# Four batches of the shared feed-forward moved ahead of the expert slots, with a ring for the split weights and two buffers in the last norm

## The chip, the cores and the metric

The kernel runs on one core of a Trainium2 chip. The metric is device time in microseconds (us) of one execution; for the kernel before, the median of 3 runs is 815.3 us (815.09 to 816.34). Differences of 0.2% (1.6 us) are about what repeated runs can tell from nothing. The engines named are TensorE (PE; PEld is its weight load), VectorE (DVE), ScalarE (ACT), GpSimd (POOL) and SyncE (SP, whose queue starts most DMAs).

## The reference, cut to what matters

The input `x` has 16 batches of 512 tokens with 128 channels. Two residual blocks follow one another: a recurrent mixer, and a feed-forward block that adds a routed mixture of 8 experts (two for each token) to a shared part that all tokens pass.

```python
x = x + layernorm(attn(layernorm(x)))        # mixer: r, k, v projections, a scan, Wo
x = x + layernorm(ffn(layernorm(x)))

# ffn, with E = 8, K = 2, D = 128, F = 512, NS = 8 shared experts of F / NS
logits = flat @ gate_W.T
top_v, top_i = top_k(softmax(logits), K)     # gates
g = silu(einsum('td,edf->etf', flat, w1_e));  u = einsum('td,edf->etf', flat, w3_e)
routed = einsum('te,etd->td', gates, einsum('etf,efd->etd', g * u, w2_e))
shared = einsum('nbsf,nfd->bsd', silu(h @ w1_s) * (h @ w3_s), w2_s) / 8
return 0.5 * shared + 0.5 * routed
```

## The kernel before, in words

Every engine has its own instruction list, written out by hand, and they are tied by semaphores. An engine takes its instructions strictly in order, so a wait holds up all that stands behind it. The helper `pipeline` calls a function for each t and puts work of neighbouring batches side by side; with `head=NB` all steps are written out, otherwise the middle ones are a loop on the engine. `Own` counts an engine's own instructions, since an engine also waits for its own results. Four stages follow one another:

1. **Mixer and routing**, t = 0 to 20 (`step` of each engine). In step t the first norm and the transposes belong to batch t-1, the projections to t-2, the scan and `Wo` to t-3, the residual and next norm to t-4, and the routing to t-5. POOL then scatters the rows of batch t-6 with 8 indirect DMAs (L532) into `xs_rows`, sorted by expert, and needs `idx` (L1145) for it. PE's part of the routing is the gate logits (L834) and the prefix sums (L862 to L866), without which VectorE can't finish `idx`. ACT works on the exponentials (L664), the transposed batch `xfT` (L655) and the normed batch `xf` (L626). `xfT` is also written to DRAM for the shared part. The expert weights are split into a high and a low half (`w13h`, `w13l`) two at a time in steps 4 to 12 (`splits`), kept whole in SBUF, and written to an image in DRAM by `image_w13` in step 12.
2. **The first shared batch and the table.** In the last step and behind it, PE computes shared batch 0: four chunks, each with `shared_up` (6 matmuls of 512 columns) and `shared_down` (4 matmuls in the program, 8 in the trace). ACT applies Silu to a chunk (L637) and VectorE multiplies (`hidden`, L996). VectorE weaves these into the slot table (L1211 to L1238). SP writes padding rows (L426) and, once all scatters have landed, loads the rows of slot 0.
3. **71 expert slots** (`tile`): PE L892, L909 and `up`; ACT L717, L726, L733; VectorE L1248, L1258; POOL scatters the results (L583) and fetches weights (L563).
4. **The remaining 15 shared batches, the sum with the routed rows, and the last norm**: `shared` of ACT and PE, `combine` of VectorE, `last_norm` of POOL, `carry` of SP. In step t of `combine`, VectorE does the four `hidden` of batch m = t-1, adds shared and routed parts and takes the statistics of batch b = t-2 (L1296, L1303, L1329), and adds the residual of batch r = t-3 (L1320). Between them POOL computes the inverse deviation (L513, L515), and ACT scales (L752). `veps2`, `nmean2`, `rstd2`, `nbias2` and `fn` have one buffer each, so L1334 waits for L752 of the batch before.

In this stage the results of `shared_down` stay in PSUM (`ps_sh`, two banks) until L1296 reads them, which is why a shared batch and its combination are two steps apart at most:

```python
ps_fg, ps_fu, ps_sh = bank[0:2], bank[2:4], bank[5:7]
...
    wait(dve, fn_ready, b)
    v.tensor_scalar(veps2[:, :], mv2[:, :, 1], EPS, None, ALU.add).then_inc(shared_used, 1)
```

## Time and profile before

| what | value |
|---|---|
| median of 3 runs | 815.3 us |
| the profiled execution's own time | 817.34 us |
| its span, first to last instruction | 815.4 us |
| PE, PEld, DVE, ACT, POOL busy | 83%, 71%, 59%, 45%, 56% |
| mean granted TensorE clock | 0.924 |
| DMA moved | 105.54 MB |

The busy shares are means over four unlike stages, so they are read by stretch. The granted clock is 1.0 at the full 2.4 GHz and 0.5 at 1.2 GHz. In a row of the timeline stand the start in us, the time in us, engine, line, operation, output and inputs, the count of merged instructions, and in brackets how long the engine had been idle before it and what released it. A matmul row of PE whose count is 8 or more has been merged. SPq is SP's queue.

### The profile page before, as it was taken

What the parts mean: (1) busy time and instruction counts of PE and PEld (TensorE: products, weight loads), DVE (VectorE), ACT (ScalarE), POOL (GpSimd) and SP (SyncE); (2) the same over time, 40 slices, a digit from 0 to 9 for tenths busy, and PEclk for the clock granted to TensorE, in tenths of its full rate; (3) what the DMA queues carried; (4) which work ended last, traced back from release to release, by engine and by line L of the source; (5) the groups of instructions that cost most, each with busy time, mean ns of one, the idle gap of its engine ahead of it and who ended that gap; (6) DMA issues with size and microseconds to landing.
All of it is one profiled execution on the core that took longest, in us unless ns stands there. A gap on an engine that the chain in (4) does not pass through costs nothing.

```text
span 815.4 us, 16099 instructions
## 1 busy us (share of the span) xinstructions
PE 675.7 (83%) x4587; PEld 577.4 (71%) x4587; DVE 483.2 (59%) x1683; ACT 370.2 (45%) x954; POOL 454.4 (56%) x483
## 2 busy tenths in 40 slices
PE   5686556678655559999899899999899989999992
PEld 2343323344334459999899899999899978888881
DVE  5999697897885524444444444444444435666663
ACT  4664546666533214444344344444344425544452
POOL 3247878878887715666555556666565542222321
PEclk9998778988875759999999999999999999999997
DMA  9124412293112382224886862122712123334331
GB/s 272 50 97 144 155 36 79 85 383 127 56 67 81 119 290 61 53 58 146 282 299 237 303 238 56 52 56 75 275 54 54 45 79 112 121 103 115 108 108 42
DMA packets 82237, 105.54 MB, mean 129 GB/s; under 512 B 16247, under 2 KB 66187, under 8 KB 78746
## 3 DMA queue, kind: packets, MB, share of 16 engines
q1 hardware_dynamic: 63040, 51.58, 20.7%
q0 software_dynamic: 19136, 53.56, 19.1%
q8 instruction: 12, 0.20, 0.1%
q14 instruction: 23, 0.19, 0.1%
q10 hardware_dynamic: 26, 0.01, 0.0%
HBM read 126.78 MB, written 38.99 MB: 203 GB/s over the span
## 4 chain that ended last, share of the span: by engine, by line
PE 51%; POOL 17%; issue 11%; DVE 9%; DMA 9%; ACT 2%; SPq 0%; POOLq 0%; ACTq 0%; DVEq 0%
PE bank L892 13%; POOL xs_rows L532 11%; PE bank L789 10%; PE bank L790 10%; PE bank L791 9%; PE bank L806 6%; DMA w13h<-expert_weights,wcol 5%; POOL rstd L513 3%; DMA w13l<-expert_weights,wcol 2%; PE bank L909 2%; POOL rstd L548 1%; POOL ys_rows L583 1%; DVE st L951 1%; PE bank L815 1%; PE bank L816 1%
## 5 line engine op out<-in xcount | busy, mean ns | idle before, releaser
L583 POOL DMA_INDIRECT ys_rows<-raw,yrow x142 | 141.5, 997 | 133.4 <-ACT raw L733 106.6
L532 POOL DMA_INDIRECT xs_rows<-xf,idx x128 | 136.7, 1068 | 41.4 <-issue 37.9
L717 ACT ACTIVATE xT<-bank 128x512 f32<-128x512 f32 x142 | 85.1, 599 | 76.4 <-PE bank L791 72.1
L733 ACT ACTIVATE raw<-bank,ygate 128x128 f32<-128x128 f32 x142 | 44.4, 364 | 114.4 <-PE bank L892 114.4
L1248 DVE TENSOR_TENSOR th<-bank,xT 128x512 f32<-128x512 f32 x72 | 49.8, 692 | 78.3 <-PE bank L791 78.0
L1248 DVE TENSOR_TENSOR ekcnt<-bank,xT 128x512 f32<-128x512 f32 x70 | 48.4, 691 | 78.7 <-PE bank L791 78.4
L789 PE MATMUL bank<-xsTh,w13h 128*128 128x256 f32 x288 | 86.4, 300 | 9.2 <-DMA w13h<-expert_weights,wcol 8.1
L513 POOL TENSOR_TENSOR rstd<-veps,mhalf 128x4 f32<-128x4 f32 (+2 forms) x39 | 48.5, 1243 | 73.4 <-DVE nmean L1335 54.2
L789 PE MATMUL bank<-xsTh,w13l 128*128 128x256 f32 x280 | 82.4, 294 | 2.9 <-DMA w13l<-expert_weights,wcol 2.7
L790 PE MATMUL bank<-xsTl,w13h 128*128 128x256 f32 x288 | 82.7, 287 | 0.0
L791 PE MATMUL bank<-xsTh,w13h 128*128 128x256 f32 x288 | 82.6, 287 | 0.0
L790 PE MATMUL bank<-xsTl,w13l 128*128 128x256 f32 x280 | 79.0, 282 | 0.0
L791 PE MATMUL bank<-xsTh,w13l 128*128 128x256 f32 x280 | 78.7, 281 | 0.0
L996 DVE TENSOR_TENSOR enk<-bank,ek 128x512 f32<-128x512 f32 x64 | 44.3, 692 | 56.3 <-ACT ek L637 49.3
L806 PEld LDWEIGHTS bank<-w2s,enk 128*128 128x128 f32 x512 | 67.1, 193 | 12.2 <-DVE enk L996 7.2
L815 PE MATMUL bank<-xT,mix_w 128*128 128x512 f32 x96 | 60.7, 718 | 16.0 <-ACT xT L687 16.0
L806 PE MATMUL bank<-w2s,enk 128*128 128x128 f32 x512 | 68.9, 278 | 4.2 <-DVE enk L996 4.0
L637 ACT ACTIVATE ek<-bank 128x512 f32<-128x512 f32 x64 | 37.9, 592 | 61.2 <-PE bank L791 58.6
L789 PEld LDWEIGHTS bank<-xsTh,w13h 128*128 128x128 f32 x288 | 55.8, 194 | 11.0 <-issue 8.4
L816 PE MATMUL bank<-xT,mix_w 128*128 128x512 f32 x96 | 58.7, 699 | 0.0
L789 PE MATMUL bank<-fxTh,sh_l 128*128 128x512 f32 x128 | 56.7, 443 | 0.9 <-issue 0.9
L791 PEld LDWEIGHTS bank<-xsTh,w13h 128*128 128x128 f32 x288 | 56.2, 195 | 0.0
(173 smaller groups left out, 1660.0 us busy)
## 6 DMA issues: line engine op xcount, KB each, us to landing
xf<-xs_rows SPq DMA_DIRECT2D x71, 132.0 KB, 2.2
stage<-ys_rows SPq DMA_DIRECT2D x16, 512.0 KB, 4.3
x_all<-in_L_attn_x_dram SPq DMA_DIRECT2D x16, 256.0 KB, 5.2
stage<-in_L_ffn_w_e_dram SPq DMA_DIRECT2D x4, 1024.0 KB, 8.5
xfT_batches<-xfT SPq DMA_DIRECT2D x16, 256.0 KB, 2.0
expert_weights<-w13h SPq DMA_DIRECT2D x1, 4096.0 KB, 14.6
expert_weights<-w13l SPq DMA_DIRECT2D x1, 4096.0 KB, 26.8
xfT<-xfT_batches SPq DMA_DIRECT2D x16, 256.0 KB, 2.6
```

Source lines behind the costliest of these rows:

```text
L513: me.did(g.tensor_tensor(rs, ve, mhalf[:, 0:width], ALU.pow))
L532: pool.indirect_dma_start(xs_d[:, :], bass.IndirectOffsetOnAxis(ap=idx[:, q, k * J + j:k * J + j + 1], axis=0), xf[:, q, j, :], None).then ...
L583: pool.indirect_dma_start(ys_d[:, :], bass.IndirectOffsetOnAxis(ap=yrow[:, at, j:j + 1], axis=0), ys[:, at % 2, j * D:(j + 1) * D], None, ...
L717: s.activation(sg[n], ps_g[n][:, :], ACT.Silu).then_inc(silu_ready, 1)
L789: p.matmul(dst, ll, rh, start=True, stop=False)
L790: p.matmul(dst, lh, rl, start=False, stop=False)
L791: return p.matmul(dst, lh, rh, start=False, stop=True)
L806: last = p.matmul(ps_sh[q][:, j * P:(j + 1) * P], fh[:, c % 2, j * P:(j + 1) * P], w2s[:, c, :], start=(c == 0 and j == 0), stop=(c == C - ...
L815: p.matmul(dst[:, :], mix_w[:, n, 0, :], xT[:, par, 2:T + 2], start=True, stop=False)
L816: return p.matmul(dst[:, :], mix_w[:, n, 1, :], xT[:, par, 1:T + 1], start=False, stop=True)
L892: last = p.matmul(ps_y[par][:, j * D:(j + 1) * D], hT[par][:, c, j * P:(j + 1) * P], wbuf[at][:, 4 * F + c * D:4 * F + (c + 1) * D].bitcas ...
L1248: v.tensor_tensor(hT[par][:, n * C // 2:(n + 1) * C // 2, :].rearrange("p c s -> p (c s)"), ps_u[n][:, :], sg[n], ALU.mult).then_inc(h_rea ...
```

## The change

- **Four shared batches instead of one come ahead of the slots** (`EARLY = 4`). With chunks numbered i = 4 b + c, PE does up 0 and 1 in step 18, behind the `Wo` matmuls and ahead of the routing sums; down 0, up 2, down 1, up 3 in step 19, again between the logits and the sums; down 2, up 4, down 3, up 5 in step 20; the rest behind the last step. Before its first slot it waits until the fourth result is saved. ACT does Silu 0 and 1 at the end of step 18, 2 and 3 in step 19, 4 and 5 in step 20, the rest behind. VectorE does hidden 0 and 1 in step 19, 2 and 3 in step 20, 4 and 5 ahead of the table, 6 and 7 in it, and 8 to 15 behind it.
- **Results are kept in SBUF.** ACT copies each finished `ps_sh` bank into `shs`, a ring of 6 batches (`keep`). `shared_down` waits for that copy, VectorE's sum reads `shs`, and the last stage runs shared batch m = t+3 beside the combination of batch t-2.
- **`fxT` gets a buffer of its own** (it was `xfT`), so shared batches can be loaded while the mixer still writes `xfT`. PSUM banks are exchanged: `xfT` 1 to 5, `v` 4, 5 to 1, 4, `ps_sh` 5, 6 to 4, 6.
- **The split weights use a ring** of 4 x 2560 columns in place of two whole arrays. The image is written in four pairs of DMAs of 1 MB in steps 6, 8, 10 and 12 instead of one pair of 4 MB in step 12. ACT waits for the first two pairs before it overwrites their ring places in steps 8 and 10.
- **In the last norm** `veps2`, `nmean2`, `rstd2`, `nbias2` and `fn` have two buffers; L1334's counterpart waits for the batch two before, and the residual sum stands behind the statistics.
- The loops of the last stage on SP, ACT, PE and DVE are written out.

```diff
-    EARLY, EARLY_SPLIT = 1, 2
+    EARLY, KEPT = 4, 6
...
-        w13h = sb("w13h", [P, E, 2, F], F32R)
-        w13l = sb("w13l", [P, E, 2, F], F32R)
+        wb = sb("wb", [P, WB, WROW], F32R)
...
-        fxT = xfT
+        fxT = sb("fxT", [P, 2, T])
+        shs = sb("shs", [P, KEPT, T])
...
-            def image_w13():
-                sp.wait_ge(hi_ready, 2 * E)
-                sp.wait_ge(lo_ready, 2 * E)
-                for n, flat in enumerate((flat_h, flat_l)):
-                    sp.dma_start(wimg_d[:, 2 * F * n:2 * F * (n + 1)].rearrange("(e p) f -> p e f", p=P),
-                                 flat.bitcast(F32).rearrange("p (e f) -> p e f", e=E)).then_inc(split_out, 16)
+            def image_w13(group):
+
+                sp.wait_ge(hi_ready, E // 2 * (group + 1))
+                sp.wait_ge(lo_ready, E // 2 * (group + 1))
+                rows = slice(group % 2 * (E // 2) * P, (group % 2 + 1) * (E // 2) * P)
+                for low in range(2):
+                    cols = slice((2 * low + group // 2) * F, (2 * low + group // 2 + 1) * F)
+                    sp.dma_start(wimg_d[rows, cols].rearrange("(e p) f -> p e f", p=P),
+                                 ring_part(group, low).bitcast(F32).rearrange("p (e f) -> p e f", f=F))\
+                      .then_inc(split_out[group % 2], 16)
...
+            def load_f(n):
+
+                sp.wait_ge(xfT_out[n % 2], 16 * (n // 2 + 1))
+                wait(sp, fxT_ready, n - 1)
+                sp.dma_start(fxT[:, n % 2, :], xfT_d[n * P:(n + 1) * P, :]).then_inc(f_in[n % 2], 16)
...
+            for n in range(2, 4):
+                load_f(n)
             sp.wait_ge(pads_ready, 1)
...
+            for n in range(4, EARLY + 2):
+                load_f(n)
             sp.wait_ge(table_ready, 1)
...
-                    wait(sp, shared_used, b - 1)
+                    wait(sp, own["acc"], (b - 2) * (J + 2) + 1)
...
+            def keep(b):
+
+                act.wait_ge(down_done, C * (b + 1))
+                wait(act, combined, b - KEPT + 1)
+                s.activation(shs[:, b % KEPT, :], ps_sh[b % 2][:, :], ACT.Copy).then_inc(saved, 1)
+
+            def early_silu(i):
+
+                silu(i // C, i % C)
+                if i >= C and i % C == 1:
+                    keep(i // C - 1)
+                if i % C == 0 and i >= C or i == 1:
+                    split_f((i + C - 1) // C + (i > 1))
...
+                    for i in range(2 * (t - NB - 2), 2 * (t - NB - 1)):
+                        early_silu(i)
...
-                    wait(pe, shared_used, b - 1)
+                    wait(pe, saved, b - 1)
...
+                if t == NB + 2:
                     pe.wait_ge(lo_ready, 2 * E + 2)
                     pe.wait_ge(exps_ready, NB)
-                    pe.wait_ge(fxT_ready, 1)
-                    shared_up(0, 0, 0)
+                    pe.wait_ge(xT_ready, NB)
+                    for i in range(2):
+                        up_of(i)
+                if t > NB + 2:
...
+                    for i in range(2 * (t - NB - 3), 2 * (t - NB - 2)):
+                        down_of(i)
+                        up_of(i + 2)
...
+            for i in range(4, C * EARLY):
+                down_of(i)
+                if i + 2 < C * EARLY:
+                    up_of(i + 2)
+            pe.wait_ge(saved, EARLY)
...
-                m, b, r = t - 1, t - 2, t - 3
+                m, b, r = t - 1 + EARLY, t - 2, t - 3
...
-                                                ps_sh[par].rearrange("p (j d) -> p j d", d=D), ALU.add))
+                                                shs[:, b % KEPT, :].rearrange("p (j d) -> p j d", d=D), ALU.add))
...
-                    wait(dve, fn_ready, b)
-                    v.tensor_scalar(veps2[:, :], mv2[:, :, 1], EPS, None, ALU.add).then_inc(shared_used, 1)
+                    wait(dve, fn_ready, b - 1)
+                    v.tensor_scalar(veps2[:, par, :], mv2[:, :, 1], EPS, None, ALU.add).then_inc(combined, 1)
```

How the order moves, at three places. First ACT's list in steps 18 to 20, before (`expl` is the routing exponential, L626 the norm `xf`, `ek` is Silu's output, `fxTh` the high half of a shared batch):

```order
L699 ACTIVATE an<-bank,rstd 128x128 x3
L655 ACTIVATE xfT<-bank 128x512 [waits xfT_psum,xfT_out_even,logits_psum]
L664 ACTIVATE expl<-ldiff 128x32 [waits ldiff_ready]
L626 ACTIVATE xf<-x_all,nbias,rstd 128x128 [waits scattered3,ln3_rstd]
L626 ACTIVATE xf<-x_all,nbias,rstd 128x128 x3
L632 ACTIVATE fxTh<-xfT 128x512 [waits f_in_even]
L655 ACTIVATE xfT<-bank 128x512 [waits xfT_psum,xfT_out_odd,logits_psum]
L664 ACTIVATE expl<-ldiff 128x32 [waits ldiff_ready]
L637 ACT_TABLE_LOAD [waits fgu_psum,v_psum]
L637 ACTIVATE ek<-bank 128x512 [waits y_ready]
```

The same place now:

```order
L723 ACTIVATE an<-bank,rstd 128x128 x3
L647 ACT_TABLE_LOAD [waits fgu_psum,v_psum]
L647 ACTIVATE ek<-bank 128x512 [waits y_ready]
L647 ACTIVATE ek<-bank 128x512 [waits fgu_psum]
L642 ACTIVATE fxTh<-fxT 128x512 [waits f_in_odd]
L677 ACTIVATE xfT<-bank 128x512 [waits xfT_psum,xfT_out_even,logits_psum]
L686 ACT_TABLE_LOAD
L686 ACTIVATE expl<-ldiff 128x32 [waits ldiff_ready]
L635 ACTIVATE xf<-x_all,nbias,rstd 128x128 [waits scattered3,ln3_rstd]
L635 ACTIVATE xf<-x_all,nbias,rstd 128x128 x3
L647 ACT_TABLE_LOAD [waits fh_ready]
L647 ACTIVATE ek<-bank 128x512 [waits fgu_psum]
```

Silu and the routing exponential now alternate, with a table load at each turn: five in all from here on (two more follow in step 20), where there was one.

Second, PE's list in step 19, between the logits of batch 14 and the routing sums. Before:

```order
L826 MATMUL bank<-ident,xf 128x128 x4
L834 MATMUL bank<-vcol,xfT 128x8 x4
L862 MATMUL bank<-both,upper 128x32
L864 MATMUL bank<-both,ones 128x24
L864 MATMUL bank<-both,ones 128x16
```

Now (L835 is `shared_down`, L818 to L820 are `shared_up`):

```order
L864 MATMUL bank<-ident,xf 128x128 x4
L872 MATMUL bank<-vcol,xfT 128x8 x4
L835 MATMUL bank<-w2s,enk 128x128 x4
L818 MATMUL bank<-fxTh,sh_l 128x512
L819 MATMUL bank<-fxTl,sh_h 128x512
L820 MATMUL bank<-fxTh,sh_h 128x512
L818 MATMUL bank<-fxTh,sh_l 128x512
L819 MATMUL bank<-fxTl,sh_h 128x512
L820 MATMUL bank<-fxTh,sh_h 128x512
L835 MATMUL bank<-w2s,enk 128x128 x4
...
L908 MATMUL bank<-both,upper 128x32
```

Two chunks' downs and ups stand ahead of the sums that `idx` of batch 14 needs.

Third, the end of VectorE's list, behind the last `hidden` (L996, now L1040). Before:

```order
L1320 TENSOR_TENSOR y<-xT,x_all 128x512 [waits out_done_odd,fn_ready]
L1329 BN_AGGR mv<-st 128x2 [waits own_acc]
L1329 BN_AGGR mv<-st 128x2 x3
L1334 TENSOR_SCALAR veps<-mv 128x4 [waits fn_ready,own_acc]
L1335 TENSOR_SCALAR nmean<-mv 128x4
L1296 TENSOR_TENSOR ekcnt<-stage,bank 128x512 [waits fn_ready,ysum_ready,down_done]
```

One step of that end now, which stands there five times over:

```order
L1348 TENSOR_TENSOR ekcnt<-stage,shs 128x512 [waits fn_ready,ysum_ready,saved]
L1355 BN_STATS st<-ekcnt 128x6 [waits own_acc]
L1355 BN_STATS st<-ekcnt 128x6 x3
L1372 BN_AGGR mv<-st 128x2 [waits own_acc]
L1372 BN_AGGR mv<-st 128x2 x3
L1377 TENSOR_SCALAR veps<-mv 128x4 [waits fn_ready,own_acc]
L1378 TENSOR_SCALAR nmean<-mv 128x4
L1382 TENSOR_TENSOR y<-xT,x_all 128x512 [waits out_done_odd,fn_ready]
```

Before, one batch was summed (L1296) behind the last hidden; now five are (L1348), with no shared work beside them.

## Rows read from the trace of the kernel before

**Rows 1.** The page's fourth part: the chain that ended last, by engine.

```profile
PE 51%; POOL 17%; issue 11%; DVE 9%; DMA 9%; ACT 2%; SPq 0%; POOLq 0%; ACTq 0%; DVEq 0%
```

**Rows 2.** Stretches: length, busy (count) per engine, granted clock, DMA share, GB/s.

```profile
200.00:240.00 40.00, 27.50 (x129) 15.73 (x127) 34.83 (x125) 22.89 (x76) 32.19 (x34) 0.88 0.18 63
268.00:272.00 4.00, 3.22 (x17) 2.13 (x15) 3.32 (x9) 1.22 (x3) 3.08 (x4) 1.00 0.40 119
740.00:780.00 40.00, 40.00 (x248) 35.38 (x247) 25.78 (x76) 19.48 (x39) 11.31 (x13) 1.00 0.36 106
```

**Rows 3.** Timeline: first and last of the 60 Silus of stage 4.

```profile
661.27 0.60 ACT L637 ACTIVATE ek<-bank 128x512 f32<-128x512 f32 x1 [1.83 <-issue]
...
797.50 0.60 ACT L637 ACTIVATE ek<-bank 128x512 f32<-128x512 f32 x1 [1.69 <-PE bank L791]
```

**Rows 4.** Timeline of VectorE from the last hidden to the end.

```profile
798.13 0.69 DVE L996 TENSOR_TENSOR enk<-bank,ek 128x512 f32<-128x512 f32 x1 [0.82 <-ACT ek L637]
...
800.07 0.69 DVE L1296 TENSOR_TENSOR ekcnt<-stage,bank 128x512 f32<-128x512 f32 x1
...
803.27 0.69 DVE L1320 TENSOR_TENSOR y<-xT,x_all 128x512 f32<-128x512 f32 x1 [1.13 <-ACT xT L752]
...
804.37 0.16 DVE L1335 TENSOR_SCALAR nmean<-mv 128x4 f32<-128x4 f32 x1
...
807.81 0.69 DVE L1320 TENSOR_TENSOR y<-xT,x_all 128x512 f32<-128x512 f32 x1 [3.28 <-ACT xT L752]
```

**Rows 5.** Timeline of VectorE: one batch's sum and its last statistic, undisturbed.

```profile
669.18 0.69 DVE L1296 TENSOR_TENSOR ekcnt<-stage,bank 128x512 f32<-128x512 f32 x1 [0.32 <-POOL stage L599]
...
671.54 0.16 DVE L1335 TENSOR_SCALAR nmean<-mv 128x4 f32<-128x4 f32 x1
```

**Rows 6.** The routed rows' tile `stage`: POOL's additions (min/median/max ns), and its loads.

```profile
L599 POOL TENSOR_TENSOR stage<-stage x16: 1278/1286/1293, 667.8 to 795.3; 128x512 f32<-128x512 f32 x16
...
DMA to landing us min/median/max: 3.9/4.3/5.1
```

**Rows 7.** Timeline of steps 18 and 19: what the routing of batches 13 and 14 waits for.

```profile
247.52 0.21 PE L862 MATMUL bank<-both,upper 128*128 128x32 bf16 x1 [0.50 <-DVE both L1103]
...
248.88 0.17 DVE L1145 CAST idx<-posf 128x8 int32<-128x8 f32 x1
...
251.25 1.03 POOL L532 DMA_INDIRECT xs_rows<-xf,idx  x1 [0.20 <-issue]
...
252.18 0.61 ACT L655 ACTIVATE xfT<-bank 128x512 f32<-128x512 f32 x1
```

**Rows 8.** Timeline: `idx` of batches 14 and 15, and POOL's last scatter.

```profile
259.03 0.31 DVE L1145 CAST idx<-posf 128x8 int32<-128x8 f32 x1
...
267.55 0.17 DVE L1145 CAST idx<-posf 128x8 int32<-128x8 f32 x1
...
282.56 0.96 POOL L532 DMA_INDIRECT xs_rows<-xf,idx  x1 [0.30 <-issue]
```

**Rows 9.** Timeline: one chunk's up at 1.2 GHz, first and last matmul, and a down.

```profile
263.28 0.77 PE L789 MATMUL bank<-fxTh,sh_l 128*128 128x512 f32 x1
...
265.56 0.63 PE L791 MATMUL bank<-fxTh,sh_h 128*128 128x512 f32 x1
...
277.69 1.85 PE L806 MATMUL bank<-w2s,enk 128*128 128x128 f32 x8 [1.90 <-DVE enk L996]
```

**Rows 10.** Timeline: the table load for Silu, the table's end, and PE's first two slots.

```profile
266.58 1.28 ACT L637 ACT_TABLE_LOAD   x1 [2.44 <-PE bank L791]
...
276.73 0.22 DVE L1238 SCALAR_TENSOR_TENSOR slot_row<-slotno,slot_r 128x71 int32<-128x71 f32 x1
...
290.73 0.69 PE L909 MATMUL bank<-ident,xf 128*128 128x128 f32 x2 [11.19 <-DMA xf<-xs_rows]
...
300.63 0.39 PE L789 MATMUL bank<-xsTh,w13h 128*128 128x256 f32 x1 [2.30 <-DMA w13h<-expert_weights,wcol]
```

**Rows 11.** The page's sixth part: one of the two writes of the weight image.

```profile
expert_weights<-w13l SPq DMA_DIRECT2D x1, 4096.0 KB, 26.8
```

205 lines of the change are left out of this document (106 added, 99 removed).

## The prediction

> **What bounds the kernel now.** I read the chain that ended last, then the stretches, then the timeline of each place where the bound changes hands. The chain gives PE half of the span and POOL a sixth [rows 1]. The stretches say where: from 200 to 240 us POOL is busy 32 of 40 us, and its scatters follow each other with only 0.3 us between; from 740 to 780 us PE is busy all 40 us [rows 2]. So the mixer is set by POOL, the last stage by PE, and between them lies a passage in which neither works fully: POOL's last scatter starts at 282.56 [rows 8], PE transposes its first slot at 290.73 after 11.19 us of idling, and waits again for slot 1's weights until 300.63 [rows 10]. The change moves three shared batches from the stage where PE is full into that passage. What follows is a sum of three terms: what leaves the last stage, what its end then lacks, and what the passage can't hide.
>
> **Term 1, the last stage: −27.7 us.** The 60 Silus of the 15 batches run from 661.27 to 797.50, so a chunk takes 136.23/59 = 2.31 us and a batch 9.24 [rows 3]. Three batches fewer are 27.7. Added there is one copy from PSUM by ACT for each batch, about a Silu's 0.60 us; ACT then has 4 x 0.60 for Silu, 0.6 each for split and copy and some 1.8 for scaling, 5.4 of 9.24, and I cost it at nothing. Its cover is ACT's wait for PE; gone, it would be 0.6 x 12 = 7.2. Written-out loops: nothing, 0 to −1.
>
> **Term 2, the end: +12 us.** Before, PE's last batch left one sum to make; now five, because combination t handles batch t-2 while shared work is at t+3. Before, from the last hidden's end at 798.82 to the last residual's end at 808.50 are 9.7 us [rows 4]. Now: statistics of batch 10, residual 9 and sum 11 take 0.7 + 0.7 + 0.7 = 2.1 us. Then come four more steps. What one of them costs has several claimants:
> - VectorE alone: from the sum's start 669.18 to the statistic's end 671.70 are 2.52 us, and the residual adds 0.69 [rows 4, 5]: 3.2.
> - The way through POOL and ACT: from 804.53 (end of the statistic) to 807.81 (residual) are 3.28 us [rows 4]. With two buffers it lies beside the next batch's statistics, so a step is 3.3.
> - The routed rows: a load takes 4.3 us to land, POOL's addition 1.29 [rows 6], the sum 0.69; two buffers, so (4.3 + 1.3 + 0.7)/2 = 3.15, to 3.5 with the 5.1 us load. POOL's own list (1.29, and the two operations of the deviation, some 1.5 with gaps) is 3.0. The addition for the next batch stands ahead of the deviation and may hold it for some tenths.
>
> I take 3.4. The floor is 3.2; the ceiling is 4.54, the distance of the last two residuals with single buffers [rows 4]. After sum 15: 1.8 for its statistics, 3.28, 0.69, together 5.8. The two-buffer vectors gain here about 1.9 us, since the last statistics no longer wait for ACT. The end is then 2.1 + 4 x 3.4 + 5.8 = 21.5, less 9.7: +11.8, say 12, with 11 and 16.4 as bounds.
>
> **Term 3, the passage: +8 us.** PE's order puts ups and downs ahead of the sums that `idx` needs, so I follow the lists.
> - Step 18. PE was free 0.5 us ahead of the sums at 247.52 [rows 7], at 1.2 GHz. An up there takes 265.56 − 263.28 + 0.43 = 2.7 us [rows 9]. Two of them move the sums to 252 or so, and `idx` of batch 13, 1.5 us behind them, from 249.05 to 253.4. POOL issued its scatter at 251.25 with `idx` 2 us old: POOL loses 2.1.
> - ACT, from 252.2: a table load of 1.28 [rows 10], two Silus and a split (1.8), and only then `xfT` of batch 14, which started at 252.18 [rows 7]: +3.4. The logits follow, then two downs and two ups ahead of the sums: 2 x (1.85 + 2.6) = 8.9 us at 1.2 GHz [rows 9], 4.6 at 2.4 GHz by the 2.31 of a chunk. PE has been busy since the logits, so I take 6.2. `idx` of batch 14 moves from 259.3 [rows 8] to 265.9. POOL's turn for it: 16 scatters of 1.27 us end with the one that starts at 282.56, so 263.5, and 265.6 with its loss. Another 0.4.
> - Step 20 likewise (one 4.6 us block, one table load on either side): `idx` of batch 15 from 267.7 to about 274.3; POOL needs it at 276.1. Hidden. POOL's last scatter starts at 285.1, 2.5 later.
> - The table: 267.7 to 276.95 before [rows 8, 10], 9.2 us; with hidden 4 to 7 and a split instead of 0 to 2, 10.4: 284.7. POOL's first weight fetch is due at 286.3. Hidden by 1.6. Behind SP's new wait (`load_f(5)` wants the split behind hidden 9, about 286.8) stands the load of slot 0, which needs the scatters to land at 287.4: hidden by 0.6.
> - VectorE can do hidden 8 only behind the table, at 284.7 to 285.4. PE then owes downs 8 to 15 and ups 10 to 15: 6 x 2.31 + 2 x 0.93 (half of 1.85 [rows 9]) = 15.7, 0.9 for the last Silu and hidden, 0.8 for the copy it waits for: 302.8. Slot 1, at 300.63 before, follows the first transposes by 1.5 us of latency and a slot's ups of 2.9: 307.2, or +6.6. The weights of slots 1 to 3, fetched 2.5 later than before, are there.
>
> I add 1.4 for idle gaps in which PE may lose its clock between 273 and 285: +8. The floor is +2.5, POOL's loss alone. The ceiling is everything from 268 on at 1.2 GHz: 14 x 1.85 + 12 x 2.6 = 57 us, PE's end at 326, +31.
>
> The granted clock was 1.00, that is 2.4 GHz, in the 4 us from 268, though PE stood still between the chunks there [rows 2]. The Trainium skill, page "TensorE: Matmul & The Clock Gate", section "What's actually happening", has the low clock as the default that activity lifts; by it a passage with more gaps would fall back, which is the rival on the other side below.
>
> The table load row shows 1.28 us, in front of an engine that had waited 2.44 us [rows 10]. The Trainium skill, page "ScalarE: Activation LUTs", section "What ACT_TABLE_LOAD costs", gives 1283 ns for the load, as the row has it, and about 1380 ns more for a drain at every change of set. No row here can show that drain, since ACT was idle. By it the four added loads would cost 2.66 us each and my estimate for the passage rises by about 3 us, to 811.
>
> **Other parts.** The image in four pairs: a 4 MB write took 26.8 us beside its twin [rows 11], so a 2 MB pair takes some 13, and ACT asks for it two steps later, at least 26 us: hidden, with 2 us either way for scatters that meet other traffic. `w2s` and the first split stand in steps 17 and 18 now (1.2 us of VectorE): hidden by POOL. The exchanged banks move no time.
>
> **Sum.** 817.3 − 27.7 + 12 + 8 = 809.6 us for the profiled execution. That one ran 2.0 above the median of the runs, so I predict 807.6.
>
> **Rivals.**
> - *The passage is free but for POOL.* PE catches up because VectorE gets to its hiddens sooner. For it: PE was idle 11 us there. Against: VectorE's list. Term 3 is 2.5: 802.
> - *Slower: PE at 1.2 GHz from 256 to the first slot.* It waits for VectorE between chunks throughout the table, falls to the low clock, and its sums, `idx`, POOL and the first slot all slip. For it: 1.2 GHz at 247 and 277.69. Against: 1.00 from 268 [rows 2]. Fully, term 3 is 31 and the time 831; half the chunks give 819. It decides from a PE end beyond 310, 7.7 us later than mine.
> - *The end runs one batch after another.* Loads or POOL's order undo the two buffers: 4.54 a step, 812.
> - *Table turns dearer than the row.* ACT's chain holds `xfT` and Silu: +3, 811.
> - *The last stage doesn't keep 9.24 a batch.* The copy sits ahead of half the scaling and holds the third Silu of each batch: +7.2, 815, no change.
>
> **Chances.** My forecast 0.39, free passage 0.15, low clock 0.14, serial end 0.14, table turns 0.09, slower stage 0.09. A difference under 0.2% (1.6 us) is what a measurement of this kernel can't tell from no change. Faster holds the first, second, fourth and fifth: 0.77; the same 0.09; slower 0.14. My own case alone reaches from 803 to 812; for 8 in 10 I give 799 to 816.
>
> **What would show it.** Right: Silus of the last stage 2.3 us apart and 48 of them; five sums behind the last hidden, 3.3 to 3.5 apart; `idx` of batch 13 about 4 us later but that of 15 not waited for; POOL's last scatter about 2.5 later; PE's first slot near 303. Wrong: a granted clock of 0.5 in the passage, POOL waiting for `idx` of batch 15 or for the table, or residuals 4.5 apart at the end.

## The result and the profile after

The median is 806.97 us (803.91 to 809.37, 4 runs), against 815.82 us (815.09 to 816.38, 4 runs) for the kernel before in the same comparison: a ratio of 0.9862, 95% interval 0.9823 to 0.9900. The forecast was 807.6 us. The profiled execution of the changed kernel took 809.37 us, its span is 806.3, 9.1 us less than the 815.4 before.

The page of the changed kernel: its fourth part, the chain by engine. It answers to [rows 1].

```profile
PE 55%; POOL 13%; DVE 12%; issue 10%; DMA 6%; ACT 3%; SPq 0%; POOLq 0%; ACTq 0%; DVEq 0%
```

PE carries 4 points more and POOL 4 less: the mixer still hangs on POOL, but the passage between mixer and slots now hangs on PE and VectorE. VectorE gained 3 points. In the chain in order of time, 12.5 us of them stand between 268 and 308.5 us, where VectorE had none before (the slot table and the hiddens behind it), 6.5 between 232 and 268, and some 5 behind the last Silu, where PE has nothing left to do.

The timeline of the changed kernel, the first and the last of the Silus in the last stage, then the last residual. They answer to [rows 3, 4].

```profile
668.38 0.60 ACT L647 ACTIVATE ek<-bank 128x512 f32<-128x512 f32 x1 [1.83 <-issue]
...
775.71 0.60 ACT L647 ACTIVATE ek<-bank 128x512 f32<-128x512 f32 x1 [1.71 <-PE bank L820]
...
798.72 0.69 DVE L1382 TENSOR_TENSOR y<-xT,x_all 128x512 f32<-128x512 f32 x1 [2.96 <-ACT xT L779]
```

There are 48 Silus instead of 60, over 107.33 us instead of 136.23. From the last Silu's start to the last residual's end it is now 799.41 − 775.71 = 23.70 us, where it was 808.50 − 797.50 = 11.00.

The timeline of the changed kernel around the passage: the scan's result of batch 15, `idx` of batches 13 to 15, POOL's wait for the first of them, its last scatter, the end of the slot table, PE's last down, its first transposes, and the first matmuls of slots 0 and 1. They answer to [rows 7, 8, 10].

```profile
247.20 0.69 DVE L1099 SCALAR_TENSOR_TENSOR y<-th,vb 128x512 f32<-128x512 f32 x1
...
255.47 0.17 DVE L1195 CAST idx<-posf 128x8 int32<-128x8 f32 x1
...
256.47 1.03 POOL L540 DMA_INDIRECT xs_rows<-xf,idx  x1 [2.42 <-DVE idx L1195]
...
267.21 0.17 DVE L1195 CAST idx<-posf 128x8 int32<-128x8 f32 x1
...
274.43 0.17 DVE L1195 CAST idx<-posf 128x8 int32<-128x8 f32 x1
...
283.92 0.24 DVE L1290 SCALAR_TENSOR_TENSOR slot_row<-slotno,slot_r 128x71 int32<-128x71 f32 x1
...
287.87 0.96 POOL L540 DMA_INDIRECT xs_rows<-xf,idx  x1 [0.30 <-issue]
...
300.27 1.16 PE L835 MATMUL bank<-w2s,enk 128*128 128x128 f32 x8 [0.52 <-DVE enk L1040]
...
302.11 0.44 PE L953 MATMUL bank<-ident,xf 128*128 128x128 f32 x2 [0.69 <-ACT shs L653]
...
303.78 0.36 PE L818 MATMUL bank<-xsTh,wb 128*128 128x256 f32 x1 [1.23 <-DVE xsTl L1310]
...
308.45 0.28 PE L818 MATMUL bank<-xsTh,wb 128*128 128x256 f32 x1
```

Laid end to end, the marks of the two traces account for the whole difference of the spans:

| stretch | before | after | difference |
|---|---|---|---|
| start to scan result of batch 14 | 230.99 | 232.27 | +1.28 |
| step 18: to scan result of batch 15 | 13.21 | 14.93 | +1.72 |
| to the first matmul of slot 1 | 56.43 | 61.25 | +4.82 |
| to the first Silu of the last stage | 360.64 | 359.93 | −0.71 |
| to its last Silu | 136.23 | 107.33 | −28.90 |
| to the end of the last residual | 11.00 | 23.70 | +12.70 |
| the last output to DRAM | 6.90 | 6.89 | 0 |

The first line is scatter between executions, not the change: it is there from the first batch on (first scan result at 25.82 instead of 24.56), and it is gone in another execution of the changed kernel, whose scan result of batch 14 is at 228.15. The other six are the subject of what follows. These are spans. The times of the two profiled executions differ by less, 817.34 − 809.37 = 8.0 us, since the second spent 1.1 us more outside its span.

### The profile page after: what moved, and what is told of

It is laid out like the page before. It is cut to its first block, busy times and chain, and to the rows that moved or that the text cites. A ratio compares the mean times of both kernels' runs of the same rounds, so it can differ in the third digit from the quotient of the medians.

```text
span 806.3 us, 15857 instructions
## 1 busy us (share of the span) xinstructions
PE 669.0 (83%) x4587; PEld 574.5 (71%) x4587; DVE 486.3 (60%) x1683; ACT 383.9 (48%) x974; POOL 459.4 (57%) x483
## 4 chain that ended last, share of the span: by engine, by line
PE 55%; POOL 13%; DVE 12%; issue 10%; DMA 6%; ACT 3%; SPq 0%; POOLq 0%; ACTq 0%; DVEq 0%
PE bank L936 14%; PE bank L818 11%; PE bank L819 10%; PE bank L820 10%; POOL xs_rows L540 8%; PE bank L835 6%; DMA wb<-expert_weights,wcol 6%; POOL rstd L521 3%; PE bank L953 2%; POOL rstd L556 1%; DVE st L994 1%; PE bank L853 1%; POOL ys_rows L592 1%; PE bank L854 1%; DVE st L1206 1%
## 5 line engine op out<-in xcount | busy, mean ns | idle before, releaser
L818 PE MATMUL bank<-xsTh,wb 128*128 128x256 f32 x568 | 167.8, 295 | 11.2 <-DMA wb<-expert_weights,wcol 9.9
L819 PE MATMUL bank<-xsTl,wb 128*128 128x256 f32 x568 | 160.9, 283 | 0.0
L820 PE MATMUL bank<-xsTh,wb 128*128 128x256 f32 x568 | 160.6, 283 | 0.0
L818 PEld LDWEIGHTS bank<-xsTh,wb 128*128 128x128 f32 x568 | 108.2, 191 | 13.9 <-issue 13.8
L820 PEld LDWEIGHTS bank<-xsTh,wb 128*128 128x128 f32 x568 | 108.3, 191 | 0.0
L819 PEld LDWEIGHTS bank<-xsTl,wb 128*128 128x128 f32 x568 | 108.1, 190 | 0.0
L521 POOL TENSOR_TENSOR rstd<-veps,mhalf 128x4 f32<-128x4 f32 (+2 forms) x39 | 52.5, 1347 | 80.9 <-DVE nmean L1378 60.5
L571 POOL DMA_INDIRECT wb<-expert_weights,wcol x71 | 74.0, 1042 | 30.3 <-issue 30.0
L1040 DVE TENSOR_TENSOR enk<-bank,ek 128x512 f32<-128x512 f32 x64 | 43.9, 690 | 55.4 <-ACT ek L647 55.2
L835 PEld LDWEIGHTS bank<-w2s,enk 128*128 128x128 f32 x512 | 67.1, 193 | 9.5 <-DVE enk L1040 4.3
L853 PE MATMUL bank<-xT,mix_w 128*128 128x512 f32 x96 | 60.3, 714 | 15.2 <-ACT xT L709 15.2
L936 PE MATMUL bank<-wb,th 128*128 128x128 f32 x576 | 70.9, 277 | 0.9 <-DVE th L1300 0.9
L835 PE MATMUL bank<-w2s,enk 128*128 128x128 f32 x512 | 68.6, 277 | 3.0 <-DVE enk L1040 2.9
L647 ACT ACTIVATE ek<-bank 128x512 f32<-128x512 f32 x64 | 38.0, 597 | 64.7 <-PE bank L820 62.9
L936 PEld LDWEIGHTS bank<-wb,th 128*128 128x128 f32 x576 | 67.9, 194 | 1.1 <-issue 1.1
L936 PE MATMUL bank<-wb,ekcnt 128*128 128x128 f32 x560 | 68.2, 275 | 0.0
```

The source lines that it names most:

```text
L521: me.did(g.tensor_tensor(rs, ve, mhalf[:, 0:width], ALU.pow))
L571: pool.indirect_dma_start(wbuf[at].bitcast(F32), None, wimg_d[:, :], bass.IndirectOffsetOnAxis(ap=wcol[:, at:at + 1], axis=0), bounds_chec ...
L818: p.matmul(dst, ll, rh, start=True, stop=False)
L819: p.matmul(dst, lh, rl, start=False, stop=False)
L820: return p.matmul(dst, lh, rh, start=False, stop=True)
L835: last = p.matmul(ps_sh[q][:, j * P:(j + 1) * P], fh[:, c % 2, j * P:(j + 1) * P], w2s[:, c, :], start=(c == 0 and j == 0), stop=(c == C - ...
```

## Experiments

Eleven further runs, in three groups. The kernels of a group are compared with runs of the kernel before that belong to it (medians 817.0, 816.49 and 816.71 us), so across groups ratios are compared. Each trace is read by the same marks: y (the scan result of batch 15), slot 0 and slot 1 (their first matmul), S (first to last Silu of the last stage), E (last Silu's start to last residual's end). There is one trace of each kernel. The change and `again` are the same kernel, and so are `plan` and `plan_again`; from y to slot 1 they differ by 1.8 and 1.3 us, so a difference of 2 us there is not told from scatter by one trace.

| kernel | median us | ratio (95%) | y to slot 0 | y to slot 1 | S | E |
|---|---|---|---|---|---|---|
| before | 815.8 | 1 | 48.2 | 56.4 | 136.2 | 11.0 |
| the change | 806.97 | 0.9862 (0.9823–0.9900) | 56.6 | 61.3 | 107.3 | 23.7 |
| again | 806.99 | 0.9882 (0.9859–0.9905) | 58.4 | 63.1 | 107.3 | 23.7 |
| early3 | 810.31 | 0.9922 (0.9897–0.9946) | 52.3 | 60.4 | 116.5 | 19.7 |
| early2 | 817.18 | 0.9998 (0.9977–1.0019) | 52.1 | 59.9 | 125.7 | 16.1 |
| split_late | 803.91 | 0.9838 (0.9814–0.9863) | 58.4 | 61.5 | 107.3 | 23.7 |
| sums_first | 812.67 | 0.9947 (0.9916–0.9978) | 64.7 | 69.3 | 107.3 | 23.7 |
| one_norm | 807.75 | 0.9909 (0.9878–0.9940) | 58.2 | 62.9 | 107.3 | 26.4 |
| plan | 794.95 | 0.9772 (0.9726–0.9817) | 58.6 | 61.7 | 111.6 | 10.0 |
| plan_again | 797.94 | 0.9762 (0.9730–0.9794) | 58.3 | 63.0 | 111.5 | 10.0 |
| both | 796.04 | 0.9757 (0.9715–0.9799) | 58.7 | 63.4 | 111.5 | 10.0 |
| plan_split | 792.26 | 0.9688 (0.9656–0.9719) | 58.1 | 62.8 | 107.3 | 10.0 |
| both_split | 790.13 | 0.9672 (0.9635–0.9709) | 59.2 | 62.4 | 107.3 | 10.0 |

### The change once more, with three shared batches, and with two

`again` is the changed kernel itself. The two others change one line:

```diff
-    EARLY, KEPT = 4, 6
+    EARLY, KEPT = 3, 6     # early3; early2 has 2, 6
```

> The changed kernel once more, for a second trace and more times: its four runs so far lie at 803.9, 804.7, 809.2 and 809.4 us. Theory A (the spread is in where the slots wait for weights, so in stage 3): the stretch from slot 1's first matmul to the first Silu of the last stage, 359.9 us in the first trace, differs by up to 5 us between traces of this kernel, and all else agrees within 1 us. Theory B (the spread is in the passage ahead of the slots, where the clock of PE is at a boundary): slot 1's start (308.45) moves instead. Ratio to the kernel before 0.986 to 0.99 in both.

> Three shared batches ahead of the slots instead of four, all else as changed. Theory A (PE's 16 chunks end the passage): PE's passage ends 9.2 us earlier, but the slots then wait for their first rows, loaded at 291.5 and there at some 295.5, so slot 1 starts about 6.5 earlier; the last stage has one batch more, +9.1, and its end one step less, -3.6. Sum -1: within 1.5 us of the changed kernel. Theory B (POOL's late scatters set the start of the slots and PE's four batches are hidden): no gain in the passage, so +5.5.

> Two shared batches ahead of the slots, all else as changed. Theory A: the slots can't start earlier than with three, since their rows are what they wait for; the last stage +18.2 and its end -7.2 against the changed kernel, the passage -6.5: +4.5 us. Theory B: +11. It also tells what the rest of the change brings without the two further batches: against the kernel before, A expects about -5.

`again` repeats the result, and of its two theories neither holds alone: the stretch from slot 1 to the last stage differs by 1.0 us (358.9 and 359.9), the passage by 1.8, and the mixer by more than both (scan result of batch 14 at 228.15 and 232.27).

S falls by 9.2 us with every batch that leaves the last stage: from 125.7 (two early batches) to 116.5 and 107.3. From one batch (136.2) to two it falls by 10.5, since a chunk takes 2.31 us before and 2.28 in every version with written-out loops. E rises by 5.1, 3.6 and 4.0. Those two terms are what the prediction said. The passage isn't proportional to the batches in it: y to slot 1 is 56.4, 59.9 and 60.4 us for one, two and three of them, and 63.1 (`again`) or 61.3 (the first trace) for four. The second batch costs 3.5, the third 0.5, the fourth 2.7 or 0.9.

So the batches are worth: the second, together with all else that the change brings, −10.5 + 5.1 + 3.5, and 1.7 in step 18 (next experiment), a sum of −0.2, and early2 indeed measures as no change; the third −9.2 + 3.6 + 0.5 = −5.1, with 6.9 between the medians; the fourth −9.2 + 4.0 + 2.7 = −2.5 (−4.3 by the first trace), with 3.3 between them.

Both expectations missed. Theory A had `early3` within 1.5 us of the changed kernel and `early2` 4.5 above it; measured are 3.3 and 10.2, near theory B's 5.5 and 11. The step that A had wrong is the passage, 6.5 us shorter with one batch less. Slot 0 does start 6.1 us earlier, but slot 1 only 2.7. B's size comes out without B's reason, for POOL's scatters don't set the start of the slots, as the next rows show.

Why the third is nearly free and the fourth isn't, PE's timeline says. Its waits for rows and weights in slots 0 and 1, with two early batches:

```profile
295.99 0.66 PE L953 MATMUL bank<-ident,xf 128*128 128x128 f32 x2 [12.76 <-DMA xf<-xs_rows]
...
305.51 0.58 PE L818 MATMUL bank<-xsTh,wb 128*128 128x256 f32 x1 [2.86 <-DMA wb<-expert_weights,wcol]
```

and with three:

```profile
294.77 0.66 PE L953 MATMUL bank<-ident,xf 128*128 128x128 f32 x2 [3.95 <-DMA xf<-xs_rows]
...
304.57 0.58 PE L818 MATMUL bank<-xsTh,wb 128*128 128x256 f32 x1 [3.00 <-DMA wb<-expert_weights,wcol]
```

PE idles 12.76 us for the rows of slot 0 with two batches, 3.95 with three: the third batch fills that hole and nothing else moves. With four there is no such wait left ([0.69 <-ACT shs] above), PE's own work ends the passage: slot 0 starts 6.1 us later against y (58.4 and 52.3), of which the wait of 3.00 us for slot 1's weights, now gone, gives about half back. An early batch is thus free while PE waits for slot 0's rows, and what runs over that point is paid.

### The first split behind the scan result

```diff
-                if t == NB + 2:
-                    split_f(0)
...
-                        (has_b, m_cnt, m_wkv, m_y), (has_c, r_max, r_diff), (has_m, m_bprev),
+                        (has_b, m_cnt, m_wkv, m_y), (t == NB + 2, (split_f, 0)), (has_c, r_max, r_diff), (has_m, m_bprev),
```

> VectorE's first split of a shared batch in step 18 moved from the head of the step to behind the scan's last instruction. In the changed kernel's trace VectorE idles 2.28 us in front of it for ACT, and the step's y comes at 247.20 instead of 245.5. Theory A (all of the passage hangs on that step, PE's first up follows y and Wo): y, the first up, POOL's scatters and PE's end of the passage come 1.5 us earlier, the kernel is 1.5 us faster. Theory B (the passage from 275 on is PE's alone and its earlier gaps take up the shift): no difference beyond 0.5 us.

VectorE's timeline in step 18 of the changed kernel (`again`): the split, the statistics that POOL waits for, the scan result.

```profile
236.80 0.69 DVE L1034 TENSOR_TENSOR fxTl<-fxT,fxTh 128x512 fp32r<-128x512 f32 x1 [2.30 <-ACT fxTh L642]
241.51 0.17 DVE L1218 TENSOR_SCALAR veps<-mv 128x4 f32<-128x4 f32 x1
243.09 0.69 DVE L1099 SCALAR_TENSOR_TENSOR y<-th,vb 128x512 f32<-128x512 f32 x1
```

The same with the split moved:

```profile
239.62 0.17 DVE L1218 TENSOR_SCALAR veps<-mv 128x4 f32<-128x4 f32 x1
241.20 0.69 DVE L1099 SCALAR_TENSOR_TENSOR y<-th,vb 128x512 f32<-128x512 f32 x1
241.81 0.68 DVE L1034 TENSOR_TENSOR fxTl<-fxT,fxTh 128x512 fp32r<-128x512 f32 x1
```

The scan result of batch 14 is at 228.15 and 227.98, so step 18 takes 14.94 us in the first and 13.22 in the second, against 13.21 in the kernel before. At the head of step 18 the split waited 2.30 us for `fxTh`, which ACT makes at the end of its step 17, and the whole step of VectorE stood behind it. POOL, the engine that bounds the mixer, then waited 1.25 us for `veps`. Moved, the split waits for nothing, and the median is 3.1 us lower (806.99 to 803.91), where theory A said 1.5. 1.7 of them are step 18. In this trace PE also reaches slot 1 3.1 us behind slot 0 instead of 4.7, but that is not the edit's doing: `plan`, without the edit, has 3.1 too, and `both`, with it, has 4.7. The two intervals just touch (0.9859 and 0.9863). Between `plan_split` and `both_split` the same edit gives 2.1 us, between `plan` and `both` 1.2 by the ratios, both with overlapping intervals. The traces show the mechanism and the 1.7 us in step 18, which they show in all three kernels with the edit; the times show its size only roughly.

### The routing sums ahead of the ups and downs

In steps 18 to 20 PE's routing sums are issued before the shared chunks.

```diff
+                if t >= NB + 2:
+                    sums()
...
-                if within(c, NB):
-                    pe.wait_ge(both_ready, c + 1)
...
+                if t < NB + 2:
+                    sums()
```

> In steps 18 to 20 PE's routing sums stand ahead of its shared ups and downs instead of behind them. idx of batches 13 to 15 then comes 2 to 4 us earlier and POOL's last scatter about 2 earlier, while PE waits for VectorE's both in front of the sums (about 0.5 us in step 18 and 2.8 in step 19) with its shared work still to do. Theory A (PE's 16 chunks end the passage, POOL's loss is free): slot 1 starts 1 to 4 us later, the kernel 1 to 4 us slower than the changed one. Theory B (idx and POOL's scatters set the passage): slot 1 about 2 us earlier.

POOL gets `idx` of batch 13 at once and issues its last scatter 39.1 us after y (285.74 − 246.66) instead of 42.2 in `again` (285.28 − 243.09) and 40.7 in the first trace: up to 3.1 us won on the engine that bounds the mixer. The kernel is slower all the same, 0.9947 against 0.9882, some 5 us, more than the 1 to 4 of theory A. PE's bracketed waits for the sums:

```profile
262.12 0.21 PE L888 MATMUL bank<-both,upper 128*128 128x32 bf16 x1 [2.83 <-DVE both L1159]
...
274.26 0.21 PE L888 MATMUL bank<-both,upper 128*128 128x32 bf16 x1 [2.75 <-DVE both L1159]
```

and the stretch from y to the end of the slot table, for the changed kernel (`again`; length, busy per engine, granted clock, DMA share, GB/s):

```profile
243.09:281.88 38.79, 30.94 (x180) 26.53 (x180) 26.92 (x108) 21.27 (x44) 27.44 (x30) 0.85 0.29 93
```

and with the sums first:

```profile
246.66:291.73 45.07, 33.99 (x179) 28.66 (x180) 26.64 (x108) 21.18 (x44) 30.98 (x33) 0.78 0.31 96
```

PE waits 5.6 us for VectorE with its chunks queued behind the wait. The stretch is 6.3 us longer, and that is the whole loss: slot 0 starts 64.7 us after y instead of 58.4. For the same matmuls (one record is missing) PE is busy 3.1 us longer at a mean granted clock of 0.78 instead of 0.85, and it stands still 3.2 us longer. `idx` of batch 15 is only 0.3 us later against y, but the table behind it takes 15.9 us instead of 9.9, because the hiddens 4 to 7 that stand ahead of it and in it wait for PE's ups.

This answers two questions. POOL's last scatter doesn't end the passage. In every trace with four early batches, this one too, PE's first transposes start 17.95 or 17.96 us behind the end of the table: hidden 8 stands behind the table in VectorE's list, and from there PE's remaining chunks take their time. And the low clock that the prediction feared is real: here it makes about half of the loss, in a kernel with two waits of 2.8 us between PE's blocks. No run changes the clock alone.

### One buffer for the vectors of the last norm

```diff
-                    v.tensor_scalar(veps2[:, par, :], mv2[:, :, 1], EPS, None, ALU.add).then_inc(combined, 1)
-                    wait(dve, fn_ready, b - 1)
+                    wait(dve, fn_ready, b)
+                    v.tensor_scalar(veps2[:, 0, :], mv2[:, :, 1], EPS, None, ALU.add).then_inc(combined, 1)
...
```

> The vectors of the last norm (veps2, nmean2, rstd2, nbias2) in one buffer again, with the wait for ACT's scaling of the batch before; fn keeps two and the residual stays behind the statistics. Theory A (the second buffer carries the end: five batches are combined there one behind the other): a step at the end takes VectorE's 0.3 us behind the scaling plus the 3.3 us way through POOL and ACT, 3.6 to 3.7, against 3.63 now, and the last statistic waits: from the last hidden to the end 0.5 to 3 us more. Theory B (the vectors' second buffer is what keeps a step at 3.6 instead of 4.54): 4 to 5 us more.

VectorE in the end part, one of five steps, with one buffer: it waits for ACT's scaling before it may write `veps2`.

```profile
784.66 0.17 DVE L1377 TENSOR_SCALAR veps<-mv 128x4 f32<-128x4 f32 x1 [0.88 <-ACT xT L779]
...
785.41 0.68 DVE L1348 TENSOR_TENSOR ekcnt<-stage,shs 128x512 f32<-128x512 f32 x1
...
789.29 0.68 DVE L1348 TENSOR_TENSOR ekcnt<-stage,shs 128x512 f32<-128x512 f32 x1
```

A step is 3.88 us here, 4.09 on the mean of the four distances, against 3.63 with two buffers, and E is 26.4 instead of 23.7: the second buffer is worth 2.7 us in the trace, 1.8 in the four steps and 0.8 behind the last sum. That is inside theory A's 0.5 to 3 and below theory B's 4. By the ratios it is 0.9909 against 0.9882, some 2 us with overlapping intervals. It is a small part of the change.

### The surplus of combinations spread over the stage

Four early batches leave five combinations for the end, where only VectorE, POOL and ACT work. The chunks are PE's; the combinations needn't run one to a step. In `plan` four steps do two. VectorE's list, cut; ACT, POOL and SP follow the same plan:

```diff
+    PLAN = {2: [0], 3: [1], 4: [2, 3], 5: [4], 6: [5, 6], 7: [7], 8: [8, 9], 9: [10], 10: [11, 12], 11: [13],
+            12: [14], 13: [15]}
...
+                bs = PLAN.get(t, [])
+                shared(0)
+                if len(bs) == 2:
+                    o = sums(bs[0])
+                    last_stats(bs[0], o)
+                shared(1)
+                if len(bs) == 2:
+                    last_aggr(bs[0], o)
+                    residual_of(bs[0] - 1)
```

`both` is `plan` with the moved split of `split_late`.

> Combinations catch up in the last stage: in steps 4, 6, 8 and 10 VectorE, ACT, POOL and SP combine two batches instead of one, so one sum is left behind the last hidden instead of five. All work is the same. Theory A (VectorE then has 10.1 us of work in such a step against PE's 9.2, so each costs about 1 us, and each batch taken from the end saves 3.6): last stage +4, end -14.5, 10 us faster than the changed kernel. Theory B (PE can be ahead of VectorE by one chunk only, so each second combination of 3.2 us stands wholly in PE's way): +13 - 14.5, within 2 us of it.

> plan and split_late together: the two act in different stages, so their gains add. By theory A of plan and the -3 us measured for split_late, 13 us faster than the changed kernel, about 794. If something else sets the end of either stage, less than the sum.

> The planned order once more, on the same chip as the two others, so that differences of 1 to 3 us can be told. 0.977 of the kernel before by the earlier run. If its executions fall at both 795 and 800 again, a part of the spread is in the slots' weight fetches: by theory A the executions' spans differ in the slot stage (first matmul of slot 1 to first Silu of the last stage 358 against 364), by rival B in the mixer.

E is 10.0 us instead of 23.7, and S is 111.6 instead of 107.3: of 13.7 us won at the end, 4.3 are lost in the stage, as theory A had it. `plan` and `plan_again` (0.9772, 0.9762) agree, 1.1% below `again`, 9 us where 10 were expected. `both` gives 0.9757, not to be told from them: of the 13 us expected some 10 came, and the 3 of `split_late` don't show in its times, though its step 18 is 13.21 us. The 4.3 us have a place. PE's only waits between 670 and 775 us in `plan_again`:

```profile
702.88 0.50 PE L838 MATMUL bank<-fxTh,sh_l 128*128 128x512 f32 x1 [0.82 <-DVE fxTl L1054]
722.21 0.50 PE L838 MATMUL bank<-fxTh,sh_l 128*128 128x512 f32 x1 [0.70 <-DVE fxTl L1054]
741.80 0.51 PE L838 MATMUL bank<-fxTh,sh_l 128*128 128x512 f32 x1 [0.95 <-DVE fxTl L1054]
761.12 0.50 PE L838 MATMUL bank<-fxTh,sh_l 128*128 128x512 f32 x1 [0.69 <-DVE fxTl L1054]
```

Four waits for four double steps, each for the low half of the next batch, which VectorE makes behind the second combination's statistics.

### That split ahead of the second sum

```diff
                 if len(bs) == 2:
+                    if EARLY + 2 <= m + 1 < NB:
+                        split_f(m + 1)
                     o = sums(bs[1])
                 if bs:
                     last_stats(bs[-1], o)
-                if EARLY + 2 <= m + 1 < NB:
+                if len(bs) != 2 and EARLY + 2 <= m + 1 < NB:
                     split_f(m + 1)
```

> In the steps with two combinations VectorE makes the low half of the next shared batch (fxTl) ahead of the second sum instead of behind its statistics. In the trace of the planned order TensorE waits for fxTl in exactly the four double steps, 0.82, 0.70, 0.97 and 0.71 us, 3.2 in all, and nowhere else in the stage. Theory A (the double step's cost is that late split, an order of VectorE's list): the waits go, the 48 Silus span 108 us instead of 111.6, and the time is 3.2 us lower than the plan's, about 0.973 of the kernel before. Rival B (VectorE is simply full in a double step: 4 hiddens 2.8, split 0.7, two combinations 6.4, of a step's 9.2): the wait moves to a hidden and the stage stays at 111 us; the time is the plan's within 1.

> The same edit, and the first split behind m_y in step 18. Theory A: the two savings are independent (1.7 us in step 18 before POOL's last scatters, 3.2 in the last stage), so this is 1 to 2 us below the kernel with the early split alone, about 0.971 of the kernel before. Rival B: the 1.7 us in step 18 doesn't survive, because TensorE's backlog of ups and downs ends the passage whatever POOL does; then it equals the kernel with the early split alone, and the first slot's first matmul follows the scan output y of batch 15 by 58 to 60 us.

The four waits are gone: from 670 us on PE's only wait is the one for the last hidden. The first and the last Silu with the split ahead, and the last residual:

```profile
670.32 0.60 ACT L657 ACTIVATE ek<-bank 128x512 f32<-128x512 f32 x1 [1.82 <-issue]
...
777.65 0.60 ACT L657 ACTIVATE ek<-bank 128x512 f32<-128x512 f32 x1 [1.69 <-PE bank L840]
...
786.97 0.69 DVE L1393 TENSOR_TENSOR y<-xT,x_all 128x512 f32<-128x512 f32 x1 [2.96 <-ACT xT L794]
```

S is 107.33, exactly the changed kernel's without any double step, and E 10.0. The time is 5.7 us below `plan_again` (792.26 and 797.94, intervals apart), where theory A said 3.2: the waits of 3.2 us stood for 4.2 of S (the weight load ahead of such a matmul shows 1.01 us of waiting where the matmul shows 0.82), and the remaining 1.5 lie within the scatter. So VectorE isn't full in a double step; the split stood too late in its list. `both_split` has the lowest time of all, 790.13 us, 0.9672 (0.9635 to 0.9709); its lead over `plan_split` is inside the intervals. Theory A of that experiment holds for the trace (step 18 is 13.21 us in it, and slot 0 follows y by 59.2) and is not settled by the times. This version beats both kernels, by some 27 us the one before and by 15 to 17 us the change.

The question put with `plan_again`, whether a part of the spread between executions is in the slots' weight fetches, has an answer in the traces. From slot 1 to the first Silu it is 357.9, 361.3, 361.9, 359.1 and 363.7 us in `plan`, `plan_again`, `plan_split`, `both_split` and `both`, though their code there is the same. PE's waits for weights in that stretch, in `plan` and in `plan_again` (us in total, times, longest):

```profile
PE bank L838 <- DMA wb<-expert_weights,wcol: 9.0, 10, 1.7
```

```profile
PE bank L838 <- DMA wb<-expert_weights,wcol: 11.3, 11, 1.8
```

They are 9.0, 11.3, 11.6, 10.3 and 11.6 us in the order above. PE is busy 346.9, 348.1, 348.3, 346.9 and 349.7 us for the same 2964 matmuls. The two sums leave 1.9 to 2.4 us in all five, so the stretch differs by these two things. `plan` and `plan_again`, the same kernel, differ there by 3.4 us, 2.3 of them waits for weights, while their spans differ by 3.1: theory A holds for this pair. Why a fetch comes later in one execution than in another stays open.

## Why the prediction was right, and where it wasn't

**The sum.** It had −27.7, +12 and +8, a profiled execution of 809.6 and a median of 807.6. Measured are −28.9 for the last stage, +12.7 for the end, +7.8 for slot 1's start (308.45 − 300.63), and −0.7 in the slots, which it had at nothing. Every term came out within 1.2 us, and the first two by their own mechanism.

A part of this closeness is luck. Of the 7.8 us of the third term 1.3 are the start offset between the two executions; without it the change moved slot 1 by 6.5 us in this trace (1.7 + 4.8) and by 8.4 in `again` (1.7 + 6.7), and inside the term two errors cancel, as told below. The median 806.97 lies between two pairs of runs, 803.9 and 804.7, 809.2 and 809.4, so its distance of 0.6 us from the forecast says little. The gain is 8.9 us by this comparison (0.9862) and 10.0 by `again` (817.0 and 806.99), against a forecast of 7.7.

**Term 1, the last stage.** 2.28 us a chunk instead of 2.31, 47 distances: 1.2 us more than the term, the loops' 0 to −1 among them. ACT's copy cost nothing, as its cover (ACT's wait for PE) promised; the rival of a slower stage falls.

**Term 2, the end.** The working had a step at 3.4, between 3.2 and 4.54. The five sums start at 778.10, 782.24, 785.30, 788.96 and 792.62: 4.14, 3.06, 3.66, 3.66, a mean of 3.63. The shortest step, 3.06, is even under the floor of VectorE alone, since statistic, residual and sum overlap by some tenths. In the first and the last the residual waits for ACT's scaling (0.60 and 0.41 us); in the third a statistic is held up by POOL, as the last section shows. The gain of the second buffer was sized at 1.9 us, all of it behind the last sum; `one_norm` finds 0.8 there, and 1.8 in the four steps. Its 3.9 to 4.7 a step is what the serial rival would have looked like.

**Term 3, the passage.** Right in most of its steps: POOL waits for `idx` of batch 13 (2.42 us, predicted 2.1) and for no later one; the table ends at 284.16 (predicted 284.7); PE's first transposes are at 302.11 (302.8), 17.95 us behind the table (predicted 18.1). Step 19's block of two downs and two ups took 6.25 us, for which the working had 6.2. The step that failed is in the other parts: "`w2s` and the first split stand in steps 17 and 18 now (1.2 us of VectorE): hidden by POOL". The split's own 0.69 us is not what it costs. It stood first in step 18 and waited 2.28 us for ACT's `fxTh` (at 240.24), and all of VectorE's step with it, so POOL was not a cover but the next in the queue: it idled 1.26 us for `veps`. Step 18 took 1.72 us more, which `split_late` gives back whole. It could have been seen beforehand: in the program's order ACT makes `fxTh` as the last thing of its step 17, and VectorE asks for it as the first of step 18. POOL's last scatter is therefore 5.3 us later instead of 2.5 (1.3 of start offset, 1.7 of step 18, 2.3 of `idx` 13).

The working also leaves a term unsaid. For `idx` of batch 14 it gives 259.3 + 3.4 + 6.2, which is 268.9, and writes 265.9. Its number comes out only if PE's new work fills a wait that PE had before, in front of the sums of batch 14. The timeline of the kernel before has that wait:

```profile
257.66 0.21 PE L862 MATMUL bank<-both,upper 128*128 128x32 bf16 x1 [2.94 <-DVE both L1103]
```

And the sign for the low clock, a PE end beyond 310, lies 7.2 us behind the 302.8 of the forecast, not 7.7.

On the other side of the balance the steps behind were cheaper than worked out. `idx` of batch 13 was only 2.1 us behind its forecast, though 3.0 (1.3 and 1.7) late for reasons outside it: −0.9. `idx` 14 came 11.7 us after it, predicted 12.5: −0.8. `idx` 15 came 7.2 after that, predicted 8.4: −1.2. The table ended 9.7 behind `idx` 15, predicted 10.4: −0.7. Together −3.6, against the +3.0: that is why PE's first transposes at 302.11 look like the forecast of 302.8. These steps are not the same in every execution: `idx` 14 follows `idx` 13 by 11.7 us here and by 13.8 to 14.0 in seven of the eleven traces with this order of PE's list.

**The 1.4 us for the clock** were the right size in the wrong place. Between 273 and 285 us, where the prediction put them, nothing was lost. Stretches of the changed kernel (columns as above), the passage and the first slots:

```profile
275.00:295.00 20.00, 19.64 (x121) 17.10 (x122) 12.89 (x28) 6.41 (x12) 11.84 (x12) 1.00 0.62 190
...
303.00:309.00 6.00, 5.22 (x31) 5.25 (x32) 3.08 (x15) 1.58 (x3) 0.00 (x0) 0.72 1.00 422
```

The granted clock is 1.00, that is 2.4 GHz, while PE works off its backlog. It falls to 1.2 GHz in slot 0, behind the waits of 0.69 and 1.23 us: from 304.45 to 307.84 a matmul follows the other at 0.21 us instead of 0.12, some 15 of them, so about 1.4 us. From the first transposes to slot 1 it is 6.3 us where 4.4 was predicted, and that is most of the difference. Those waits alone don't decide it: all ten traces with four early batches have them, and in three (`split_late`, `plan`, `both_split`) PE stays fast and reaches slot 1 3.1 us behind slot 0 instead of 4.6 to 4.7.

Earlier in the passage PE did run at 1.2 GHz. The start of step 19's block in the changed kernel, and the logits and most of that block in `again`:

```profile
259.68:264.00 4.32, 4.32 (x20) 3.80 (x20) 3.13 (x18) 1.69 (x5) 3.36 (x5) 0.60 0.26 88
```

```profile
254.60:261.00 6.40, 6.33 (x23) 5.75 (x24) 3.92 (x19) 4.32 (x8) 4.97 (x6) 0.50 0.26 87
```

From the first logit to the sums PE takes 7.2 us in the first and 8.6 in the second. That is the larger part of why `idx` 14 follows at 11.7 or at 14.0.

**The rivals.** *The passage is free but for POOL* falls: slot 1 is 7.8 late, 6.5 without the start offset, and `sums_first` frees POOL by up to 3.1 us without freeing the passage. *Slower through the low clock* falls for this kernel, where PE is at 1.2 GHz in step 18 and for some 4 us of step 19, and fast from 265 us to the first slot; in `sums_first` it comes true in part, with 6.3 us more from y to slot 0, about half of them by the clock. *The end one batch after another* falls with 3.63 a step. *Table turns dearer* falls: see below. *The stage doesn't keep its pace* falls with 2.28.

**What the prediction didn't ask** is how the gain divides among the batches. Its three terms are proportional in two cases only; the passage takes 3.5, 0.5 and 2.7 us (0.9 by the first trace) for the second, third and fourth batch. It also took the five combinations at the end as the price of the change, 12.7 us, though it had itself shown VectorE with 14 of 40 us free in the last stage [rows 2]. That was the larger lever: E falls by 13.7 us, and S doesn't rise once the split stands right.

## What to carry to other kernels

Cost an added instruction by its operands' arrival at its place in the list, not by its own duration: the split took 0.69 us of work and 2.3 of waiting, in front of the engine that fed the bounding one. When work is moved out of a full stage, look at what was paired with it there; here each shared batch left its combination behind, and there was room for these in the idle share of the stage. And an idle stretch is free to fill only up to the event it waits for: count, for each portion moved, whether the bracketed wait is still there.
